# Query selection per head: two sorted halves of 512, or four sorted quarters of 256 merged through a sorting network on VectorE and transposes on TensorE

### Which function is being tuned?

```python
q = proj(queries, Wq, bq, L_q)            # (2, 16 heads, 1024, 16)
k = proj(keys, Wk, bk, L_k)               # (2, 16, 154, 16)
v = proj(values, Wv, bv, L_k)
q_norm = q / jnp.linalg.norm(q, axis=-1, keepdims=True)
k_norm = k / jnp.linalg.norm(k, axis=-1, keepdims=True)
mean_scores = jnp.einsum('bhqd,bhkd->bhqk', q_norm, k_norm).mean(axis=-1)
u = max(1, L_q // TOP_FACTOR)             # 1024 // 5 = 204
_, top_idx = jax.lax.top_k(mean_scores, u)
q_sel = jnp.take_along_axis(q, top_idx[..., None], axis=2)
attn = jax.nn.softmax(jnp.einsum('bhud,bhkd->bhuk', q_sel, k) / math.sqrt(D), axis=-1)
ctx_sel = jnp.einsum('bhuk,bhkd->bhud', attn, v)
context = context.at[bidx, hidx, top_idx].set(ctx_sel)   # zeros elsewhere
```

### What was edited?

- A block of 512 tokens becomes two halves of 256, u = 0 and 1. The selector weights `ksel` and `qsel` have a copy for each half, placed at rows 16u to 16u+15 of the block's 32, so TensorE's eight products of 256 columns for a block (four of 512 before) put each head's quarter on a partition of its own. All 128 partitions carry scores, 256 wide.
- The reciprocal, the product and the 26 rounds act on rows of 256.
- Two exchanges replace the four DMAs: TensorE transposes the list (204 columns, in pieces of 128 and 76), VectorE copies it with its partners swapped, TensorE transposes it back.
- After the first exchange the maximum of the list and its reversed partner is bitonic; eight levels of maximum and minimum (16 operations of 128 columns) sort it; after the second exchange the maximum with the reversed partner gives `merged` as before.
- Counts above `tau` and counts of ties are multiplied on TensorE with two fixed 128x128 masks (`family`, `senior`, made on GpSimd early in the stage), which gives each quarter the number of entries that come ahead of it.

```diff
@@ -421,6 +421,8 @@
     W = BT * P
     DEEP = 4
     ROUNDS = -(-TOPQ // 8)
+    QW = W // 2
+    PAD = QW - TOPQ
     with ExitStack() as ctx:
...
@@ -502,10 +510,6 @@
                 if n >= DEEP:
                     sp.wait_ge(s_c, n - DEEP + 1)
                 sp.dma_start(rows8[:, n % DEEP, :], token_rows[:, n, :]).then_inc(s_a[n % DEEP], 16)
-            sp.wait_ge(s_top, 1 + ROUNDS)
-            for g in range(NB):
-                sp.dma_start(other[g * RW:(g + 1) * RW, :],
-                             top[(g ^ 1) * RW:((g ^ 1) + 1) * RW, :]).then_inc(s_ex, 16)
 
         @block.gpsimd
         def _(pool):
...
@@ -544,6 +546,16 @@
                 pool.tensor_tensor(krest[part][:, b, m, :, 0:KREST],
                                    kTs[part][:, m, None, k0 + KMAIN:k0 + KEYS].to_broadcast([P, HC, KREST]),
                                    hmask[:, :, None].to_broadcast([P, HC, KREST]), ALU.mult)
+
+            pool.wait_ge(s_fam, 1)
+            pool.tensor_copy(family[:].rearrange("p (a h) -> p a h", h=H),
+                             lane[:, None, :].to_broadcast([P, P // H, H])).then_inc(s_fam, 1)
+            pool.wait_ge(s_fam, 2)
+            for b in range(B):
+                pool.memset(family[b * P // B:(b + 1) * P // B, (1 - b) * P // B:(2 - b) * P // B], 0.0).then_inc(s_fam, 1)
+                pool.wait_ge(s_fam, 3 + b)
+            pool.affine_select(out=senior[:], in_=family[:], compare_op=ALU.is_ge, fill=0.0, base=-1,
+                               pattern=[[1, P]], channel_multiplier=-1).then_inc(s_fam, 1)
 
             for n in range(NT):
                 one = slice(n, n + 1)
...
@@ -624,10 +636,12 @@
                 pe.wait_ge(s_qs, blk + 1)
                 wait(pe, s_qn, blk)
                 for m in range(KC):
-                    pe.matmul(psR[numerator(blk), 0, :], ksel[:, m, b, :], qT[:, m, blk * W:(blk + 1) * W],
-                              start=(m == 0), stop=(m == KC - 1))
-                    mm = pe.matmul(psR[denominator(blk), 1, :], qsel[:, m, :], qsq[:, m, :],
-                                   start=(m == 0), stop=(m == KC - 1))
+                    for u in range(2):
+                        first, last = m == 0 and u == 0, m == KC - 1 and u == 1
+                        pe.matmul(psR[numerator(blk), 0, 0:QW], ksel[:, m, b, u, :],
+                                  qT[:, m, blk * W + u * QW:blk * W + (u + 1) * QW], start=first, stop=last)
+                        mm = pe.matmul(psR[denominator(blk), 1, 0:QW], qsel[:, m, u, :],
+                                       qsq[:, m, u * QW:(u + 1) * QW], start=first, stop=last)
                 mm.then_inc(s_qsm, 1)
 
             pe.wait_ge(s_ke, 1)
...
@@ -641,8 +655,28 @@
                 if 0 <= i - 5 < NT and (i - 5) % BT == BT - 1:
                     cosines((i - 5) // BT)
             pe.wait_ge(s_xt, NT)
-            pe.wait_ge(s_sel, 9)
-            for t in range(BT):
+
+            def exchange(level, source):
+                for k, width in enumerate((P, TOPQ - P)):
+                    mm = pe.transpose(psT[0:width, 0, k * P:(k + 1) * P], source[:, k * P:k * P + width],
+                                      keep.ident[:])
+                mm.then_inc(s_ex, 1)
+                pe.wait_ge(s_exe, level + 1)
+                for k, width in enumerate((P, TOPQ - P)):
+                    mm = pe.transpose(psT[:, 1, k * P:k * P + width], topT[0:width, k, :],
+                                      keep.ident[0:width, 0:width])
+                mm.then_inc(s_back, 1)
+
+            pe.wait_ge(s_top, 1 + ROUNDS)
+            exchange(0, top[:, 0:TOPQ])
+            pe.wait_ge(s_net, 18)
+            exchange(1, net[:, 0, PAD:QW])
+            pe.wait_ge(s_fam, 5)
+            pe.wait_ge(s_cnt, 2)
+            pe.matmul(psC[:, 0, 0:1], family[:], count[:, 0:1], start=True, stop=False)
+            pe.matmul(psC[:, 0, 0:1], senior[:], count[:, 1:2], start=False, stop=True).then_inc(s_cnt, 1)
+            pe.wait_ge(s_sel, 5)
+            for t in range(2):
                 mm = pe.transpose(psT[:, 0, t * P:(t + 1) * P], work[:, t * P:(t + 1) * P], keep.ident[:])
             mm.then_inc(s_dt, 1)
 
...
@@ -688,7 +722,7 @@
 
             def norms(blk):
                 act.wait_ge(s_qsm, blk + 1)
-                act.activation(qn[numerator(blk), :], psR[denominator(blk), 1, :], ACT.Sqrt).then_inc(s_qn, 1)
+                act.activation(qn[numerator(blk), :], psR[denominator(blk), 1, 0:QW], ACT.Sqrt).then_inc(s_qn, 1)
 
             for i in range(NT + 6):
                 if i < NT:
...
                 for m in range(KC):
                     own = hmask[:].rearrange("p (g j) -> p g j", j=2)
-                    for b in range(B):
-                        dve.tensor_scalar(ksel[:, m, b, 0:H].rearrange("p (g m j) -> p m g j", m=KC, j=2)[:, m], own,
-                                          kbar[:, m, b:b + 1], 1.0 / KEYS, ALU.mult, ALU.mult)
-                    ins = dve.tensor_copy(qsel[:, m, 0:H].rearrange("p (g m j) -> p m g j", m=KC, j=2)[:, m], own)
+                    for u in range(2):
+                        heads = slice(u * H, (u + 1) * H)
+                        for b in range(B):
+                            dve.tensor_scalar(
+                                ksel[:, m, b, u, heads].rearrange("p (g m j) -> p m g j", m=KC, j=2)[:, m], own,
+                                kbar[:, m, b:b + 1], 1.0 / KEYS, ALU.mult, ALU.mult)
+                        ins = dve.tensor_copy(
+                            qsel[:, m, u, heads].rearrange("p (g m j) -> p m g j", m=KC, j=2)[:, m], own)
                 ins.then_inc(s_ks, 1)
 
             def add_rows(n):
...
@@ -775,7 +813,7 @@
             dve.wait_ge(s_qn, NB)
             dve.reciprocal(qn[:], qn[:]).then_inc(s_top, 1)
             dve.wait_ge(s_top, 1)
-            dve.tensor_tensor(rank[:], psR[:, 0, :], qn[:], ALU.mult).then_inc(s_rk, 1)
+            dve.tensor_tensor(rank[:], psR[:, 0, 0:QW], qn[:], ALU.mult).then_inc(s_rk, 1)
             for t in range(ROUNDS):
                 best, left = top[:, 8 * t:8 * t + 8], rank if t == 0 else work
                 dve.wait_ge(s_rk, 1 + t)
@@ -784,36 +822,51 @@
                     dve.wait_ge(s_top, 1 + t + 1)
                     dve.match_replace(work[:], best, left[:], -9.0).then_inc(s_rk, 1)
 
-            dve.wait_ge(s_ex, 16 * NB)
-            dve.wait_ge(s_z, 13)
-            dve.tensor_tensor(merged[:], top[:, 0:TOPQ], other[:, TOPQ - 1::-1], ALU.max).then_inc(s_sel, 1)
+            def exchanged(level):
+                dve.wait_ge(s_ex, level + 1)
+                for k, width in enumerate((P, TOPQ - P)):
+                    own = psT[0:width, 0, k * P:(k + 1) * P]
+                    new, old = (t.rearrange("p (g u h) -> p g u h", u=2, h=(H, RW)[level])
+                                for t in (topT[0:width, k, :], own))
+                    ins = dve.tensor_copy(new, old[:, :, ::-1, :])
+                ins.then_inc(s_exe, 1)
+                dve.wait_ge(s_back, level + 1)
+
+            dve.memset(net[:, 0, TOPQ:QW], 9.0).then_inc(s_net, 1)
+            exchanged(0)
+            dve.tensor_tensor(net[:, 0, 0:TOPQ], top[:, 0:TOPQ], psT[:, 1, TOPQ - 1::-1],
+                              ALU.max).then_inc(s_net, 1)
+            done, at, span = 2, 0, QW // 2
+            while span >= 1:
+                dve.wait_ge(s_net, done)
+                old, new = (net[:, side, :].rearrange("p (a u s) -> p a u s", u=2, s=span) for side in (at, 1 - at))
+                dve.tensor_tensor(new[:, :, 0, :], old[:, :, 0, :], old[:, :, 1, :], ALU.max).then_inc(s_net, 1)
+                dve.tensor_tensor(new[:, :, 1, :], old[:, :, 0, :], old[:, :, 1, :], ALU.min).then_inc(s_net, 1)
+                done, at, span = done + 2, 1 - at, span // 2
+            exchanged(1)
+            dve.tensor_tensor(merged[:], net[:, 0, PAD:QW], psT[:, 1, TOPQ - 1::-1], ALU.max).then_inc(s_sel, 1)
             dve.wait_ge(s_sel, 1)
             dve.tensor_reduce(tau[:], merged[:], AX.X, ALU.min).then_inc(s_sel, 1)
             dve.wait_ge(s_sel, 2)
-            dve.tensor_scalar(more[:, 0], top[:], tau[:, 0:1], None, ALU.is_gt)
-            dve.tensor_scalar(more[:, 1], other[:], tau[:, 0:1], None, ALU.is_gt)
-            dve.tensor_scalar(same[:], other[:], tau[:, 0:1], later[:, 0:1], ALU.is_equal,
-                              ALU.mult).then_inc(s_sel, 1)
             dve.tensor_scalar(equal[:], rank[:], tau[:, 0:1], None, ALU.is_equal).then_inc(s_sel, 1)
+            dve.tensor_scalar(above[:], rank[:], tau[:, 0:1], None, ALU.is_gt).then_inc(s_sel, 1)
             dve.wait_ge(s_sel, 3)
-            dve.tensor_reduce(count[:, 0:1], more[:].rearrange("p a n -> p (a n)"), AX.X, ALU.add)
-            dve.tensor_reduce(count[:, 1:2], same[:], AX.X, ALU.add).then_inc(s_sel, 1)
+            dve.tensor_tensor_scan(place[:], unit[:], equal[:], 0.0, ALU.mult, ALU.add).then_inc(s_cnt, 1)
             dve.wait_ge(s_sel, 4)
```

(64 more changed lines are left out.)

### Where does the old version spend its time?

One profiled execution on the slowest core, in us unless ns is written; L12 is line 12 of the kernel. 1 busy time (PEld: TensorE's weight loads), 2 busy tenths in 40 slices (PEclk: granted clock), 3 DMA queues, 4 the chain that ended last, 5 costly groups with the idle time before them and its releaser, 6 DMA issues. The chain is left out here.

```text
span 1905.1 us, 35512 instructions
## 1 busy us (share of the span) xinstructions
PE 1626.7 (85%) x11276; PEld 1238.0 (65%) x11277; DVE 1141.6 (60%) x3215; ACT 892.0 (47%) x2105; POOL 930.1 (49%) x973
## 2 busy tenths in 40 slices
PE   5799778899999999957149966999999899999985
PEld 3577435577677777634037744788888778788874
DVE  4688498333333333364768856677777767777752
ACT  2677421233333333314036644566666656666651
POOL 3333323577677777646011126655555555555430
PEclk9899898899999999979569987899999999999998
DMA  2344320376665548353020011000002020000001
GB/s 78 124 150 144 130 68 1 110 249 209 203 217 177 174 147 256 127 217 142 0 94 2 2 32 71 1 1 1 2 1 89 17 81 1 1 1 1 2 1 44
DMA packets 84961, 160.45 MB, mean 84 GB/s; under 512 B 19372, under 2 KB 61408, under 8 KB 81760
## 3 DMA queue, kind: packets, MB, share of 16 engines
q1 hardware_dynamic: 66016, 103.69, 16.8%
q0 software_dynamic: 18816, 55.07, 8.8%
HBM read 115.81 MB, written 42.81 MB: 83 GB/s over the span
## 5 line engine op out<-in xcount | busy, mean ns | idle before, releaser
L1853 PE MATMUL ex_psG<-dp_wgu,ex_xT 128*128 x672 | 244.3, 486 | 0.6 <-SPq L1783 0.5
L1896 DVE TENSOR_TENSOR ex_hd<-ex_sg,ex_psG 128x176 f32<-128x176 f32 x168 | 56.7, 338 | 280.3 <-ACT ex_sg L1883 280.3
L2261 POOL TENSOR_TENSOR tl_ta<-tl_ta,tl_tb 128x512 f32<-128x512 f32 x64 | 84.5, 1323 | 286.8 <-DVE tl_tb L2613 286.8
L1826 POOL DMA_INDIRECT moe_outs<-ex_yo,ex_idxs x168 | 165.9, 988 | 89.3 <-issue 53.1
L1820 POOL DMA_INDIRECT ex_xg<-moe_rows,ex_idxb x168 | 163.2, 971 | 52.1 <-issue 44.2
L1859 PE MATMUL ex_psD<-dp_wd,ex_hT 128*128 x672 | 172.6, 379 | 0.6 <-ACT ex_hT L1878 0.6
L1859 PEld LDWEIGHTS ex_psD<-dp_wd,ex_hT 128*128 128x128 f32 x672 | 127.6, 190 | 44.8 <-issue 0.8
L1853 PEld LDWEIGHTS ex_psG<-dp_wgu,ex_xT 128*128 128x128 f32 x672 | 114.5, 190 | 64.4 <-issue 14.7
L2501 ACT ACTIVATE tf_pm<-tf_pm,tl_nb,tl_rqk 128x256 f32<-128x256 f32 x256 | 151.0, 594 | 9.7 <-DVE tl_nb L2644 9.1
L1873 ACT ACTIVATE ex_xT<-ex_psX 128x256 f32<-128x256 f32 x168 | 64.4, 383 | 137.8 <-PE ex_psX L1840 137.0
L1883 ACT ACTIVATE ex_sg<-ex_psG 128x176 f32<-128x176 f32 x168 | 53.3, 317 | 160.8 <-PE ex_psG L1853 160.8
(11 more groups left out here) (411 smaller groups left out, 4449.7 us busy)
## 6 DMA issues: line engine op xcount, KB each, us to landing
dp_wgu<-L_ffn_guT SPq DMA_DIRECT2D x64, 352.0 KB
tu_rows<-moe_outs SPq DMA_DIRECT2D x16, 1024.0 KB
dp_wd<-L_ffn_dT SPq DMA_DIRECT2D x64, 176.0 KB
ad_raw<-tf_split SPq DMA_DIRECT2D x16, 426.5 KB
tfw_hi<-ad_high SPq DMA_DIRECT2D x16, 426.5 KB, 4.9
tfw_lo<-ad_low SPq DMA_DIRECT2D x16, 426.5 KB, 3.0
ea_wqkv_hi<-tfw_hi SPq DMA_DIRECT2D x2, 1536.0 KB, 6.1
ea_wqkv_lo<-tfw_lo SPq DMA_DIRECT2D x2, 1536.0 KB, 9.3
```

Source lines behind the costliest of these rows:

```text
L1826: pool.indirect_dma_start(out=dp.outs, out_offset=bass.IndirectOffsetOnAxis(ap=idxs[:, u.s:u.s + 1], axis=0), in_=yo[:, u.s, :], in_offset ...
L1853: mm = pe.matmul(psG[:, a.par, 0:2 * EI], xT[:, a.par, k, :], wgu[:, bass.ds(expert_a % RING, 1), k, :], start=(k == 0), stop=(k == KC - 1))
```

### What were the times without the change?

| | |
|---|---|
| time, median of 3 runs | 1898.63 us (1898.11 to 1903.68) |
| the profiled execution | 1906.83 us, its span 1905.1 us |
| mean granted clock of TensorE | 0.937 of full speed |
| PE busy | 1626.7 us (85%) |
| VectorE (DVE) busy | 1141.6 us (60%) |
| ScalarE (ACT) busy | 892.0 us (47%) |
| GpSimd (POOL) busy | 930.1 us (49%) |
| DMA | 160.45 MB, mean 84 GB/s |

### Faster or slower?

The edit hardly moved the run time (-0.47%).

The changed kernel took 1892.40 us (median; 1891.20 to 1894.11), beside 1899.62 us for the kernel before, run along with it. The ratio is 0.9953, with a 95% interval of 0.9939 to 0.9967: faster by 6 to 12 us. The profiled execution took 1891.20 us, its span 1889.5 us.

A forecast was written before the change was run, and what follows sets the result against it. The prediction took the selection, where VectorE works alone while TensorE waits for the mask, to bound the kernel. About 21 us removed less 8.6 us added gave 12.4 us less, 1886 us, range 1881 to 1892.

The forecast's parts named there:

- The terms of the sum: Selection chain: about 21 us removed, 8.6 us added for two exchanges and the network, net 12.4 us less.
- A straight line through the durations: Selection rounds: MAX8 and MATCH_REPLACE8 times on 64 and 512 columns, interpolated to 420 and 412 ns on 256.
- The rounds: Selection on VectorE: 26 rounds on 256 columns save 26 x 0.275 + 25 x 0.263 = 13.7 us.
- The reciprocal: Start of the selection chain: the reciprocal of 3.35 us should halve, 1.7 us less.
- The wait for the DMA exchange: Selection chain after the rounds: the wait of 3.9 us for the exchange by DMA goes.
- Each exchange on TensorE: Selection chain: transposes, small copies and hand-overs estimated at 2.2 us for one exchange, 4.4 for two.
- maximum and network: Selection chain, added: 17 short dependent operations at about 0.25 us each, 4.2 us.
- merge to transposes: End of the selection: 6.5 us before, estimated 5 with half-wide rows and a TensorE trip for counts, 1.5 less.
- The rival: Selection and scores: dear hand-overs and network steps eat the 21 us, scores come 6 us late: 1905 us; slower given 0.02.
- The larger number of products and the masks: Ahead of the selection: early masks and extra selector weights cost nothing; the rival had products and masks delay scores some 6 us.
- The step that failed: From selection to next stage, which needs the mask: whatever the chain loses, the kernel should lose, 12.4 us.

### Why was the forecast right about the chain and too large for the kernel?

**The main cause of the gain.** The selection is a chain of dependent steps that runs with the other engines idle, and it got 12.6 us shorter: 54.67 us from the reciprocal to the mask before, 42.07 us after, the same to 0.02 us in a second profile of either kernel. The kernel's time fell by 7.2 us between the medians of the first comparison (1899.62 to 1892.40). Over the timed executions of the two unedited kernels the means are 1900.8 us (56 executions, the profiled one of 1906.83 us not among them) and 1891.6 us (11), 9.2 us apart, with 1.3 us either way as twice the standard error.

**The terms of the sum held.** A straight line through the durations on 64 and 512 columns gave 420 ns for MAX8 and 412 for MATCH_REPLACE8 on 256; they took 428 and 408. The rounds, forecast to save 13.7 us, saved 13.6 (38.6 to 25.0). The reciprocal went from 3.35 to 1.75 us. The wait for the DMA exchange, 3.9 us, is gone. Each exchange on TensorE was put at 2.2 us and took 2.1 and 1.9; maximum and network, put at 4.2, took 4.7; merge to transposes, put at 5, took 5.1. The forecast was 12.4 us off the chain, and the chain lost 12.6. That the sum is so close is partly luck, as the network's 0.5 us too much and the exchanges' 0.4 us too little cancel. The time put on it, 1886 us, was met with 1892.4, 0.4 us above the upper end of the stated range of 1881 to 1892. About 1 us of this lies in the start: the kernel before took 1898.63 us in the runs that the forecast started from and 1899.62 us beside the change.

**The rival did not come about.** It put the changed kernel at 1905 us, and wanted over 1 us for each hand-over between TensorE and VectorE, 0.4 us for each network step, and scores some 6 us late. An exchange with all of its hand-overs took 2.1 and 1.9 us. The network's steps took 0.29 us, overlapping in pairs: eight pairs within 4.2 us. The reciprocal behind the scores began at 908.37 and 906.96 us in two profiles of the changed kernel, and at 914.40 and 907.07 us in two of the kernel before. The larger number of products and the masks cost nothing that can be seen: with 28 useless MAX8 put into the changed kernel its chain was 2.1 us longer than that of the kernel before, and its time 2.3 us longer (1903.21 against 1900.93 us; 1.1 to 4.6 us by the interval).

**The step that failed** is that whatever the chain loses, the kernel loses. About 3.4 us of 12.6 (12.6 less 9.2, with 1.3 us of uncertainty) came back behind the mask. That stretch runs the same code in both kernels and took 936.0 and 933.4 us in two profiles of the kernel before, 939.0 and 938.3 us in two of the changed one, 3.9 us more in the mean. Of these, 2.0 us are collisions between two engines, and 1.8 us lie in the last 72 us of the kernel.

**What is shown: the collisions.** In the last stage, VectorE copies half of x from SBUF to SBUF (the on-chip memory), 0.22 us, at about the time at which GpSimd starts an operation of 1.28 us. In both profiles of the kernel before, all 32 copies took at most 0.23 us. In the two of the changed kernel, three and two of them began during GpSimd's operation and were held until it ended: 1.12, 1.34 and 0.75 us, and 1.12 and 0.99 us, 2.6 and 1.7 us lost. Each loss was passed on: from the start of a held copy to that of the next one the changed kernel took 24.2 to 24.8 us, and the kernel before 23.7 at the same places. At one of these places VectorE was 0.10 us ahead of GpSimd before and 0.24 us behind after, because it waited 0.32 us more for TensorE. That wait stands in all three profiles of the changed kernel whose chain is short, the one with reductions in place of the copies included, and in none of the other five.

The Trainium skill, "SBUF — State Buffer", section "Who interferes with whom", says that a VectorE copy in a two-port mode and a GpSimd operation exclude each other for a whole instruction, and that whichever issues first wins. The traces agree: the copy that began 0.24 us late ended 0.08 us after GpSimd's operation, and where a copy went first although its record begins 0.01 us late, GpSimd's operation took 1.37 us. The same section of the Trainium skill says that a reduction on this chip never contends. The trace agrees: one in the copy's place, also 0.24 us late, took 0.29 us in place of 1.12.

With all 32 copies written as such reductions, the stretch from the first of them to the thirtieth, in which all of the collisions lie, took 631.6 us in either kernel. With the copies it took 630.4 and 630.2 us before the change and 632.8 and 631.8 us after it. So the 2.0 us lost there are the collisions': without copies that can be held, no difference is left, in one profile of each kernel. In time, the change was then worth 12.4 us (1903.15 against 1890.73 us, 1.5 us either way on the means), as much as the chain's gain. The reductions cost the kernel before about 2.8 us (1.6 either way on the means) and the changed kernel nothing that can be measured. The two gaps, 12.4 and 9.2 us, differ by 3.2 us with 2.0 us of uncertainty.

**What stays open.** From the thirtieth copy to the end, the kernel took 71.2 to 72.2 us where the mean granted clock of TensorE was 0.89 in the first 15 us of that stretch, and 73.2 to 74.3 us where it was 0.77. The first holds for both profiles of the kernel before and one of the changed kernel; the second for the other of the changed kernel and for all four edited kernels, the one whose chain was made long again included. So eight profiles do not tell whether the change makes the longer end more frequent or whether it is chance in each execution, as is the clock ahead of the chain: in one profile of the kernel before, the last block's queries ran at 1.2 GHz and took 6.53 us; in another they took 3.70 us, with a mean granted clock of 0.88 there. Why TensorE comes later to the copies after the change is also open. A shorter chain alone does not bring all of the collisions: the kernel before with 18 rounds in place of 26 (a chain of 42.66 us) had a single slow copy, of 0.61 us, yet was faster by only 9.4 us; its end, 73.2 us, was one of the long ones.

### What carries over to other kernels?

A serial stretch with idle neighbours can be summed from the rows; interpolated durations, halved widths and short hand-overs came out within 0.2 us of the chain's total here, with single terms up to 0.5 us off. The kernel's gain is that sum less what the later, unchanged stages do with another start: where operations of two engines that hold each other up begin within tenths of a microsecond of each other, a shift of 0.3 us can cost 1 us each time. Counting the time between the same operations of the unchanged code in both kernels' profiles shows in which stretch it is lost. One profile of each kernel isn't enough to place a gain of half a per cent, so take a second one, and compare the stretches in front of and behind the change before giving their difference to it.

### What did the runs show of the hardware?

- A 128x128 copy on VectorE from SBUF to SBUF that begins while GpSimd runs a TENSOR_TENSOR of 1.28 us ends with it: 1.12 us when it began 0.24 us after GpSimd, 1.34 us when it began 0.02 us after, in place of 0.22 us. In one case it began 0.01 us after and went first: it took 0.23 us, and GpSimd's operation 1.37. Written as a reduction over an axis of length one it took at most 0.29 us in all 32 cases of the changed kernel, in three of which it began during GpSimd's operation.
- An exchange of 204 columns between partitions over TensorE and back (two transposes, two copies, two transposes) took 1.9 to 2.1 us at 1.2 GHz. The exchange by four DMAs made VectorE wait 3.9 us.
- The same code at the end of the kernel took 71.2 to 72.2 us with a mean granted clock of 0.89 in its first 15 us, and 73.2 to 74.3 us with 0.77 (three and five profiles).
